# Last pass by 18 tokens per partition, wide one-hot comparisons, and float32 scores in a vision block with routed experts

**Profile.** How to read it: one execution, slowest core, us unless ns; L and a number is a source line. 1 busy time by engine, 2 the same in 40 slices (tenths; PEclk the granted TensorE clock), 3 DMA queues, 4 the chain that set the end, 5 groups by cost and what they waited for, 6 DMA issues and landing times.

```text
span 462.3 us, 15520 instructions
## 1 busy us (share of the span) xinstructions
PE 359.2 (78%) x5998; PEld 327.0 (71%) x5998; DVE 280.0 (61%) x783; ACT 221.0 (48%) x451; POOL 196.2 (42%) x237
## 2 busy tenths in 40 slices
PE   2787879879879889786625469899899998999700
PEld 2687769769879789775523258899898898999600
DVE  2675467995886967976359924444445444555326
ACT  3555557765866867774420014444344354444200
POOL 9016314443744555243630054555555555554300
PEclk9999997985986978997555559999999999999955
DMA  8765002433432232222005021111112112121166
GB/s 307 204 182 168 4 18 65 110 92 106 113 93 65 75 102 63 85 80 71 4 1 160 0 53 41 50 54 53 53 54 59 49 55 60 50 54 40 38 228 240
DMA packets 29399, 39.28 MB, mean 85 GB/s; under 512 B 12177, under 2 KB 20793, under 8 KB 29329
## 3 DMA queue, kind: packets, MB, share of 16 engines
q1 hardware_dynamic: 25200, 29.78, 21.7%
q0 software_dynamic: 4128, 8.50, 6.5%
HBM read 28.46 MB, written 7.84 MB: 79 GB/s over the span
## 4 chain that ended last, share of the span: by engine, by line
PE 49%; DVE 19%; issue 10%; POOL 7%; ACT 6%; DMA 6%; another core or an unknown queue 2%; SPq 1%; POOLq 0%; DVEq 0%; ACTq 0%
PE PSA L1166 16%; PE PSA L1181 13%; PE PSA L948 4%; PE PSA L980 4%; PE PSA L1032 3%; DMA W2l<-yrows 3%; POOL XF L423 2%; DVE VB L871 2%; DMA W2l<-wqkv 2%; DVE REG L637 2%; PE PSA L1185 2%; DVE KBR L637 2%; DVE PTR L870 2%; POOL YP L435 1%
## 5 line engine op out<-in xcount | busy, mean ns | idle before, releaser
L1166 PE MATMUL PSA<-YT,W1h 128*128 128x128 f16 x774 | 79.9, 222 | 6.6 <-issue 4.0
L623 ACT ACTIVATE PTR<-PSA 128x768 f32<-128x768 f32 x43 | 34.9, 811 | 89.7 <-PE PSA L1166 65.7
L1166 PE MATMUL PSA<-YT,W1l 128*128 128x128 f16 (+1 forms) x516 | 77.1, 222 | 0.0
L1166 PEld LDWEIGHTS PSA<-YT,W1h 128*128 x774 | 65.0, 99 | 10.9 <-issue 6.0
L1181 PE MATMUL PSA<-W2h,PTR 128*128 x516 | 71.1, 246 | 0.7 <-issue 0.4
L467 POOL DMA_INDIRECT yrows<-KBR x43 | 43.1, 1002 | 67.1 <-DVE KBR L915 66.8
L462 POOL DMA_INDIRECT REG<-xrows,KBR x43 | 45.0, 1048 | 48.3 <-DVE KBR L892 30.6
L1181 PE MATMUL PSA<-W2l,PTR 128*128 x258 | 63.5, 246 | 0.0
L637 DVE SCALAR_TENSOR_TENSOR PTR<-PTR 128x768 f16<-128x768 f32 x43 | 41.2, 959 | 33.0 <-ACT PTR L628 28.1
L948 PE MATMUL PSA<-W2h,REG 128*108 128x192 f16 x396 | 38.4, 256 | 17.4 <-DVE REG L637 17.0
L628 ACT ACTIVATE PTR<-PTR 128x768 f16<-128x768 f32 x43 | 36.3, 843 | 30.7 <-PE PSA L1185 30.0
(11 more groups left out here) (167 smaller groups left out, 875.0 us busy)
## 6 DMA issues: line engine op xcount, KB each, us to landing
WSTG<-w SPq DMA_DIRECT2D x16, 384.0 KB, 3.6
WSTG<-w SPq DMA_DIRECT2D x16, 336.0 KB, 3.3
REG<-xt SPq DMA_DIRECT2D x12, 324.0 KB, 4.5
W1l<-xt SPq DMA_DIRECT2D x10, 324.0 KB, 3.4
VB<-VP SPq DMA_DIRECT2D x99, 19.1 KB
xrows<-REG SPq DMA_DIRECT2D x1, 1800.6 KB
out<-H SPq DMA_DIRECT2D x3, 486.0 KB
REG<-yrows SPq DMA_DIRECT2D x1, 972.0 KB
```

Source lines behind the costliest of these rows:

```text
L623: nc.scalar.activation(g.rearrange("p (h c) -> p h c", h=2), PSA[:, 2 * u * 512:(2 * u + 2) * 512].rearrange("p (h c) -> p h c", h=2)[:, : ...
L1166: ins = nc.tensor.matmul(bank(2 * u + f // (FC // 2), 128, FC // 2 * ST_)[:, w:w + ST_], weights[a, c], YT[0:rows, at:at + ST_], start=k = ...
```

**Starting point.**

- time, median of 3: 463.66 us (462.81 to 464.53)
- profiled execution: 464.33 us, span 462.3 us
- PE busy: 359.2 us (78%)
- VectorE (DVE) busy: 280.0 us (61%), 783 instructions
- ScalarE (ACT) busy: 221.0 us (48%)
- GpSimd (POOL) busy: 196.2 us (42%)
- chain that ended last: PE 49%, DVE 19%, issue 10%, POOL 7%, ACT 6%, DMA 6%

**Task.**

```python
h = tok(x, W)                                    # 64 images x 36 patches of 768 numbers @ W -> 2304 tokens x 192
y = layernorm(h)                                 # eps 1e-5
q, k, v = split(y @ W_attn.T + b_attn)           # 12 heads of 16, 36 tokens per image
att = softmax(where(causal, q @ k.T / 4, -inf))
h = h + (att @ v) @ W_o.T + b_o
flat = layernorm(h).reshape(-1, 192)
probs = softmax(flat @ router_w.T)               # 8 experts
top_w, top_i = top_k(probs, 2); top_w /= top_w.sum(-1)
out = 0
for e in range(8):
    w_e = sum(top_w * (top_i == e))
    out += w_e * (gelu(flat @ w1[e] + b1[e]) @ w2[e] + b2[e])
return h + out                                   # (64, 36, 192) float32
```

**Modification.** Three parts. First, the last pass: the 2304 tokens are dealt out 18 to each of 128 partitions instead of 108 to a tile, so that a partition's share of a batch is contiguous in memory (1,536 bytes of parts per token, several tokens together). The residual, which lies in the old order, is stored to a new DRAM tensor `hrows` once the first expert group is done and read back in the new order on the same queue. Second, the 88 comparisons that build the one-hot matrices become one comparison for all high parts and then, for each quarter of the tiles, one multiplication by the token codes and one comparison of the low parts. Third, Q and K are kept as float32 (one buffer, no low halves), and the scores are one float32 product per head group and image instead of three float16 ones; the three VectorE instructions per tile that made the low halves are gone. The store of `xrows` is also split in two, 96 partitions and 12.

```diff
--- before.py
+++ after.py
@@ -86,7 +86,8 @@
 
-        H = sb("H", [TT, NT * C])
+        HS = sb("H", [128, NT * C])
+        H = HS[0:TT, :]
         XRING, VRING, XSLOTS, WSLOTS = 4, 4, 8, 3
@@ -119,9 +120,9 @@
 
-        KROW = 2 * 2 * 2 * TT
+        KROW = 2 * 2 * TT
         KBR = sb("KBR", [128, 1500])
-        KB = KBR[0:HC, 0:KROW].bitcast(F16)
+        KB = KBR[0:HC, 0:2 * KROW]
         WT = [W2[0][:, E * W2E - (2 - p) * KT * C:E * W2E - (1 - p) * KT * C] for p in range(2)]
@@ -163,15 +164,14 @@
         BATCHES, at = [], 0
-        for tiles, home in ((6, REG[0:TT, 0:6 * 2 * C]), (6, W2[0][0:TT, 0:6 * 4 * C].bitcast(F32)),
-                            (6, W2[1][0:TT, 0:6 * 4 * C].bitcast(F32)), (3, W2[0][0:TT, 6 * 4 * C:9 * 4 * C].bitcast(F32)),
-                            (1, W2[1][0:LAST, 6 * 4 * C:7 * 4 * C].bitcast(F32))):
-            BATCHES.append((at, tiles, home))
-            at += tiles
+        for tokens, home in ((5, REG), (5, W2[0][:, :].bitcast(F32)), (4, W2[1][:, :].bitcast(F32)),
+                             (3, W2[0][:, 4 * 5 * C:].bitcast(F32)), (1, W2[1][:, 4 * 5 * C:].bitcast(F32))):
+            BATCHES.append((at, tokens, home[:, 0:2 * tokens * C]))
+            at += tokens
 
         XP = sb("XP", [TT, 2 * 2 * C], F16)
-        QM = [sb(f"QM{p}", [HC, 2 * 2 * DW], F16) for p in "hl"]
+        QM = sb("QM", [HC, 2 * 2 * DW])
         VP = sb("VP", [TT, VRING * GH * 2 * VG], F16)
@@ -212,8 +212,7 @@
         qk_mm, v_mm = sem("qk_mm"), sem("v_mm")
-        qh_done, kh_done, vh_done = sem("qh_done"), sem("kh_done"), sem("vh_done")
-        ql_done, kl_done, vl_done = sem("ql_done"), sem("kl_done"), sem("vl_done")
+        qh_done, kh_done, vh_done, vl_done = sem("qh_done"), sem("kh_done"), sem("vh_done"), sem("vl_done")
         v_in = [sem(f"v_in{n}") for n in range(2)]
@@ -221,12 +220,13 @@
         route, gap_exp = sem("route"), sem("gap_exp")
-        b2_in = sem("b2_in")
+        h_stored, h_in = sem("h_stored"), sem("h_in")
         w_in = [sem(f"w_in{n}") for n in range(WSLOTS)]
         later_in, ones_set, rows_stored = sem("later_in"), sem("ones_set"), sem("rows_stored")
-        rank_mm, count, placed, table_mm, table = sem("rank_mm"), sem("count"), sem("placed"), sem("table_mm"), sem("table")
+        rank_mm, count, table_mm, table = sem("rank_mm"), sem("count"), sem("table_mm"), sem("table")
+        high_placed, low_placed, coded = sem("high_placed"), sem("low_placed"), sem("coded")
         rows_in = [sem(f"rows_in{n}") for n in range(XRS)]
@@ -235,7 +235,7 @@
         CHOICE, GATES, COUNTED = 14, 18, 17
-        FILLS = 11
+        FILLS = 10
         V_IN = 16 * TI * GH
@@ -253,12 +253,12 @@
 
-        def keys(t, p, odd):
-            at = t % 2 * KROW + (2 * p + odd) * 2 * TT
+        def keys(t, odd):
+            at = t % 2 * KROW + odd * 2 * TT
             return KB[:, at:at + 2 * TT]
 
-        def key_pairs(t, p, c, b, r):
-            at = t % 2 * KROW + p * 4 * TT
+        def key_pairs(t, c, b, r):
+            at = t % 2 * KROW
             pairs = KB[r * 32:(r + 1) * 32, at:at + 4 * TT].rearrange("p (o c k) -> p o c k", o=2, c=2)
@@ -323,6 +323,15 @@
             return W2[p][row:row + 1, :].rearrange("p (e c) -> p e c", e=E)[:, :, FC * C:]
+
+        PARTS = [(a, a + TOPK * NT // 4) for a in range(0, TOPK * NT, TOPK * NT // 4)]
+        PART_OF = {a: n for n, (a, _) in enumerate(PARTS)}
+
+        def at_low(a, b):
+            return AT_LOW.rearrange("p (n c) -> p n c", c=ST_)[:, a:b, :]
+
+        def at_high(a, b):
+            return AT_HIGH.rearrange("p (n c) -> p n c", c=HSTEP)[:, a:b, 0:NS]
 
@@ -382,16 +391,22 @@
             sp.wait_ge(route, GATES)
-            sp.dma_start(xrows.rearrange("(t p) c -> p t c", p=TT), RB.rearrange("p (t c) -> p t c", c=ROW)).then_inc(rows_stored, 16)
+            for a, b in ((0, 96), (96, TT)):
+                sp.dma_start(xrows.rearrange("(t p) c -> p t c", p=TT)[a:b], RB[a:b].rearrange("p (t c) -> p t c", c=ROW)).then_inc(rows_stored, 16)
+            sp.wait_ge(n2_row, NT)
+            sp.wait_ge(y_done, 1)
+            sp.dma_start(hrows.rearrange("(t p) c -> p t c", p=TT), H.rearrange("p (t c) -> p t c", c=C)).then_inc(h_stored, 16)
+            sp.wait_ge(h_stored, 16)
+            sp.dma_start(HS[:, 0:B * T // 128 * C], hrows[0:B * T, :].rearrange("(p j) c -> p (j c)", p=128)).then_inc(h_in, 16)
             for u in range(2):
                 sp.wait_ge(y_stored[u], 16 * ((NS + 1 - u) // 2))
-            for n, (t, tiles, home) in enumerate(BATCHES):
-                rows = yrows[t * TT * TOPK:(t + tiles) * TT * TOPK, :].rearrange("(t p k) c -> p t (k c)", t=tiles, k=TOPK)
-                sp.dma_start(home.rearrange("p (t c) -> p t c", t=tiles), rows[0:home.shape[0]]).then_inc(parts_in[n], 16)
-            for n, (t, tiles, home) in enumerate(BATCHES):
+            parts = yrows[0:TOPK * B * T, :].rearrange("(p j k) c -> p (j k c)", p=128, k=TOPK)
+            for n, (at, tokens, home) in enumerate(BATCHES):
+                sp.dma_start(home, parts[:, 2 * at * C:2 * (at + tokens) * C]).then_inc(parts_in[n], 16)
+            for n, (at, tokens, home) in enumerate(BATCHES):
                 sp.wait_ge(summed, 2 * n + 2)
-                sp.dma_start(out[t * TT:min((t + tiles) * TT, B * T), :].rearrange("(t p) c -> p t c", t=tiles),
-                             H[0:home.shape[0], t * C:(t + tiles) * C].rearrange("p (t c) -> p t c", c=C)).then_inc(out_stored, 16)
+                sp.dma_start(out.rearrange("(p j) c -> p (j c)", p=128)[:, at * C:(at + tokens) * C],
+                             HS[:, at * C:(at + tokens) * C]).then_inc(out_stored, 16)
             sp.wait_ge(out_stored, 16 * len(BATCHES))
@@ -400,7 +415,7 @@
                      (YT[HC:HC + 1, :], 0.0), (YT[HC:HC + 1, :].rearrange("p (t c) -> p t c", t=2)[:, :, 0:2 * ST_], S_X)]
-            fills += [(QM[p][:, :].bitcast(F32), 0.0) for p in range(2)]
+            fills.append((QM[:, :], 0.0))
             fills += [(VB[:, :].bitcast(F32), 0.0), (PTR[:, :], 0.0)]
@@ -467,7 +482,7 @@
 
-            gp.wait_ge(rows_stored, 16)
+            gp.wait_ge(rows_stored, 16 * 2)
             gp.wait_ge(table, 5)
@@ -531,10 +546,10 @@
                 qk = bank(0, HC, 4 * TT)
-                nc.scalar.activation(diag(QM[0], t % 2, 2), qk[:, 0:2 * TT].rearrange("p (b q) -> p b q", q=T), ACT.Copy,
+                nc.scalar.activation(diag(QM, t % 2, 2), qk[:, 0:2 * TT].rearrange("p (b q) -> p b q", q=T), ACT.Copy,
                                      scale=S_Q / S_XW).then_inc(qh_done, 1)
                 for odd in range(2):
-                    nc.scalar.activation(keys(t, 0, odd), qk[:, 2 * TT:4 * TT], ACT.Copy, scale=KM[:, odd:odd + 1]).then_inc(kh_done, 1)
+                    nc.scalar.activation(keys(t, odd), qk[:, 2 * TT:4 * TT], ACT.Copy, scale=KM[:, odd:odd + 1]).then_inc(kh_done, 1)
 
@@ -679,14 +694,6 @@
 
-            def qk_lo(t):
-                need(dve, qh_done, t + 1)
-                need(dve, kh_done, 2 * t + 2)
-                qk = bank(0, HC, 4 * TT)
-                low(diag(QM[1], t % 2, 2), qk[:, 0:2 * TT].rearrange("p (b q) -> p b q", q=T), S_Q / S_XW, diag(QM[0], t % 2, 2)).then_inc(ql_done, 1)
-                for odd in range(2):
-                    low(keys(t, 1, odd), qk[:, 2 * TT:4 * TT], KM[:, odd:odd + 1], keys(t, 0, odd)).then_inc(kl_done, 1)
-
             def v_lo(t):
@@ -743,8 +750,6 @@
                     piece_lo(n)
-                if has(i + 2):
-                    qk_lo(i + 2)
                 if has(i + 3):
@@ -866,10 +871,14 @@
             dve.wait_ge(count, COUNTED)
-            for n in range(TOPK * NT):
-                nc.vector.tensor_scalar(AT_LOW[:, n * ST_:(n + 1) * ST_], IOTA, LOW[:, n:n + 1], None, ALU.is_equal).then_inc(placed, 1)
-                nc.vector.tensor_scalar(AT_HIGH[:, n * HSTEP:n * HSTEP + NS], IOTA[:, 0:NS], HIGH[:, n:n + 1], CODE[:, n:n + 1],
-                                        ALU.is_equal, ALU.mult).then_inc(placed, 1)
+            nc.vector.tensor_tensor(at_high(0, TOPK * NT), IOTA[:, 0:NS].unsqueeze(1).to_broadcast([TT, TOPK * NT, NS]),
+                                    HIGH.unsqueeze(2).to_broadcast([TT, TOPK * NT, NS]), ALU.is_equal).then_inc(high_placed, 1)
+            dve.wait_ge(high_placed, 1)
+            for a, b in PARTS:
+                nc.vector.tensor_tensor(at_high(a, b), at_high(a, b), CODE[:, a:b].unsqueeze(2).to_broadcast([TT, b - a, NS]),
+                                        ALU.mult).then_inc(coded, 1)
+                nc.vector.tensor_tensor(at_low(a, b), IOTA.unsqueeze(1).to_broadcast([TT, b - a, ST_]),
+                                        LOW[:, a:b].unsqueeze(2).to_broadcast([TT, b - a, ST_]), ALU.is_equal).then_inc(low_placed, 1)
 
@@ -927,13 +936,14 @@
 
-            for n, (t, tiles, home) in enumerate(BATCHES):
+            dve.wait_ge(h_in, 16)
+            for n, (at, tokens, home) in enumerate(BATCHES):
```

(28 more changed lines are left out.)

**Effect.** Run time went down by 4.3%.

| | before | after |
|---|---|---|
| median | 464.01 us (462.81 to 464.53, 4 executions) | 444.36 us (442.68 to 453.14, 4 executions) |
| ratio, 95% interval | | 0.9568 [0.9532, 0.9603] |
| profiled execution | 464.33 us, span 462.3 us | 444.34 us, span 442.4 us |
| instructions recorded | 15,520 | 14,569 |
| VectorE (DVE) busy | 280.0 us | 253.1 us |

The kernel became 4.3% faster.

The account below looks back on a forecast made before the run. It saw no single engine bounding the attention steps, VectorE the one-hots, DMA the last pass. The sum was 463.7 - 4 - 3.7 - 3.5 = 452.5 us, range 441 to 463.

Parts of the forecast that it names:

- the attention steps: Steps where work hops between engines and none bounds alone: about 8 us gained, 4 us given back, net -4 us.
- the one-hots: One-hot stage, 16.4 us and set by VectorE alone: wider instructions make 11.4 us, last products add 1.3, net -3.7 us.
- the last pass: From the last scatter's landing to the end, 22.3 us, bounded by DMA: -3.5 us, most of the time being transfer.
- VectorE's relief: Attention steps: low-half instructions removed, 1.23 us per tile, 27 us over 22 tiles, about 8 us of it in the chain.
- The score block: Attention steps: 18 full-precision products take 0.93 us where 54 f16 ones took 0.70; 4 us back in all.
- four times the float16 pitch: Score products: a full-precision trio of row groups takes four times the 39 ns of f16, so six trios take 0.93 us.
- The fear of it: Score products of three row groups don't overlap: 18 take about 2.8 us, 2.1 us on every step's chain, ending near 490 us.
- the wide instructions: One-hot stage on VectorE: one of 1892 columns, four of 473 and four of 1408 make 2.2 + 2.6 + 6.6 us.
- the last eleven table products: End of the one-hot stage: the last eleven products add some 1.3 us after VectorE's 11.4 us.
- the first reason given: Last pass: the same 5.3 MB move in pieces of several KB, named first for the -3.5 us.
- The residual's round trip: Store and reload of the residual, running under the expert steps: should cost under 1 us.

**Why the prediction was right in direction and short in size.**

The measured outcome, 444.4 us against 464.0, came from three places, and the forecast, 452.5 us, had the right three with the right signs. Every one of them was sized too small: it said -4 us for the attention steps, -3.7 for the one-hots and -3.5 for the last pass, and the traces show -8.4, -5.0 and -6.6. The largest single cause is VectorE's relief from making low halves of Q and K, 11 to 17 us, of which the longer float32 score block takes 4 to 7 us back; next comes the last pass, whose loads keep more DMA engines busy on 128 partitions than on 108.

**The attention steps, forecast -4 us, measured -8.4.** The main cause is VectorE's relief. Three instructions per tile that made the low halves of Q and K, 1.23 us of VectorE, 27 us over the 22 tiles, are gone, and what VectorE made after them comes earlier. With VectorE's instructions gone but the short float16 block kept, the kernel took 437.5 us; with them put back it took 455.0 us on the same chip. So the relief is worth 12 us between the lowest times and 17.5 between the medians, and in the profiles of these two the steps ended 11.3 us apart, where the prediction counted 8. That was the mis-sized term: the prediction put a third of the 27 us on the chain of waits, and it was near a half or more. The trace of before had it: its chain holds 11.1 us of these instructions between 55 and 225 us, 9.0 of them before 140 us. Some of this went by way of the clock, which averaged 0.87 from 60 to 190 us with the instructions put back and 0.95 without them; how much wasn't separated. VectorE's waits for ScalarE only moved: 17.0 us for the copies of Q and K became 12.4 us for the copy of V.

**The score block, forecast 0.93 us, measured 1.50.** The block of score products of one tile took 0.70 us at full clock before. The step that failed here was to take four times the float16 pitch: a trio of products over the three row groups took 250 ns, 6.4 times the 39 ns of before. The weight loads of these products took 193 ns each against 93 to 96 for float16 ones, and there are two records of each per product. The Trainium skill, "TensorE: Matmul & The Clock Gate", section "Weight-path perf modes — Fast Weight Load (FWL) and DoubleRow", says that the fast weight load is for weights that are not FP32; the two durations agree. It cost about 7 us in all: 444.4 us for the changed kernel against 437.5 for the one with the short block, two chips, by their ratios 0.9568 and 0.9425 to the kernel before. By the end of the attention steps it is 4 to 7 us where the clock stayed full (224.8 to 228.0 us against 220.9). The prediction gave it 4. The fear of it, that the row groups would not overlap and the kernel would end near 490 us, didn't come true; a block of 1.50 us lies nearer to the hoped-for 0.93 than to the 2.8 of that case.

**The clock, which the sum left out.** The steps of the changed kernel ended at 228.0 us when the granted clock stayed at full speed from 60 to 190 us, and at 236.6 us, the old time, in an execution in which it averaged 0.89 in the same stretch, of a kernel that differs only in the pieces of its last loads. The same kernel run four more times took 441.6, 440.8, 457.1 and 455.6 us. The gain of the attention steps is therefore no fixed amount: it shows in the executions that keep the clock, and in the one profile that lost it nothing was left of it, for the kernel with scores and low halves put back ended these steps at 232.2 and 236.7 us in its two profiles. The longer block alone isn't what keeps the clock: with the short block issued twice beside VectorE's old work the average was 0.92 and the kernel took 473.1 us, and with float32 scores beside that work it was 0.79 in an execution of 477.6 us (median 470.9). In all six profiles with VectorE's old work (the kernel before, the same with its last pass split, the scores put back in two, the block issued twice, the float32 block) the clock fell between 60 and 190 us, and without that work but with the short block it fell twice; in three of four profiles with the changed steps it didn't fall there. What decides it in one execution of the same code isn't shown; the two executions had the same busy time of TensorE, 4.76 us, in the 5 us ahead of the first fall of more than 3.4 us, which only one of them had.

**The one-hots, forecast -3.7 us, measured -5.0.** The lengths forecast for the wide instructions held: 2.14 us for 1892 columns against 2.2, 1.53 us for 1408 against 1.66. The later multiplications took 0.56 us in place of 0.65. The largest miss is the last eleven table products, 0.71 us in place of 1.3: they follow one another without a wait between them.

**The last pass, forecast -3.5 us, measured -6.6, and the first reason given was the wrong one.** The prediction named longer pieces and fewer blocks for VectorE to add, and said nothing of the number of partitions. With loads of 1,536 bytes on 128 partitions the pass took 21.6 us against 21.0, and with those loads in the old order in memory 21.6 too; with 108 partitions it took 27.6. The main cause is that a transfer over 108 partitions keeps fewer of the 16 DMA engines busy: a share of 0.79 and 298 GB/s, against 1.07 and 390 GB/s for the same size of piece on 128 partitions (with all engines busy the share is shown a little above 1). A piece of 1,536 bytes took 65 ns either way, but mostly 12 or 13 were under way in the first case, and never fewer than 16 in the second. The Trainium skill, "DMA: Bandwidth & Descriptors", section "Why a DMA increments its semaphore by 16 and not by 1", says that a transfer is spread over the largest number of engines, up to 16, that divides the slowest dimension of both its sides. For 108 partitions that is 12, for 128 it is 16, in line with the pieces under way; an estimate from that rule is a ratio of 0.75, and the shares measured give 0.79 / 1.07 = 0.74. The number of engines alone doesn't settle a rate, though: with the old loads and stores split into transfers of 96 and of 12 partitions at least 16 pieces were under way, but each took 116 ns, the rate fell to 182 to 271 GB/s, and the pass took 31.2 us; why stays open. VectorE's 18 blocks for 22 and the longer, contiguous stores are in the gain too. They weren't tried alone; VectorE's additions took 8.7 us in all instead of 10.2, and from the last of them to the end passed 2.2 us instead of 3.4. In the changed kernel these additions end the pass, 8.6 us in a row from 431.6 us.

**The residual's round trip through memory, forecast under 1 us, measured 0.2.** The experts' stage, in which it lies, took 163.8 us against 163.6.

**What to carry to other kernels.**

When a change takes work from one engine and gives some to another, measure each half alone: here a relief of 11 to 17 us and a longer TensorE block of 4 to 7 us hid in one figure of 8. Lay a large transfer over 128 partitions before thinking of the size of its pieces, and read the busy share of the DMA engines: here a share flat at 0.8 with work queued went with 12 or 13 pieces under way instead of 16 and more. Before a stage's gain is believed, compare the granted clock of that stage in several executions.

**What the runs showed of the hardware that was not expected.**

A float32 product of 32 rows and 72 columns, in trios over three row groups, took 250 ns a trio at full clock, against 39 ns for a trio of float16 ones. Loads of 1,536-byte pieces ran at 390 GB/s on 128 partitions, whether the pieces lay together or 196 KB apart (394 GB/s), and at 298 GB/s on 108; split in 96 and 12 partitions they fell to 182 to 271 GB/s at a busy share of 1.02 to 1.15, with 116 ns for a piece that took 65 ns before. The same attention steps, instruction for instruction, ended 8.6 to 11.8 us later in the one execution whose granted clock fell to half several times between 60 and 190 us than in the three whose clock didn't.
